# Start of a linear-attention kernel: rows of x first, K of two token tiles as Wk lands, V of tile 1 in its own period

**Trace summary.** One profiled execution on the slowest core, in us unless ns is written; L12 is line 12 of the kernel. 1 busy time (PEld: TensorE's weight loads), 2 busy tenths in 40 slices (PEclk: granted clock), 3 DMA queues, 4 the chain that ended last, 5 costly groups with the idle time before them and its releaser, 6 DMA issues.

```text
span 1592.9 us, 27895 instructions; the slowest of 8 cores (1586.7 to 1592.9 us)
## 1 busy us (share of the span) xinstructions
PE 1526.9 (96%) x8304; PEld 695.3 (44%) x8304; DVE 798.4 (50%) x1389; ACT 947.4 (59%) x1721; POOL 63.8 (4%) x82
## 2 busy tenths in 40 slices
PE   4876999999999999999999999999999999999998
PEld 2433555555555555552444444444444444444333
DVE  4463766666666665246444444444434443444332
ACT  4434555555555555566666666666666666666671
POOL 2000000000000000000000000000000000000000
PEclk9888999999999999999999999999999999999999
DMA  9938544444444443233232233223322331232121
GB/s 175 266 93 185 160 146 146 146 147 146 146 147 146 146 146 114 66 75 106 73 113 87 86 113 113 79 94 111 116 71 95 113 120 62 105 113 93 56 90 66
DMA packets 71837, 186.05 MB, mean 117 GB/s; under 512 B 8432, under 2 KB 16624, under 8 KB 69904
## 3 DMA queue, kind: packets, MB, share of 16 engines
q1 hardware_dynamic: 43408, 108.09, 21.0%
q0 software_dynamic: 28288, 76.19, 17.5%
HBM read 142.95 MB, written 50.39 MB: 121 GB/s over the span
## 4 chain that ended last, share of the span: by engine, by line
PE 91%; DMA 3%; DVE 2%; ACT 2%; issue 1%; SPq 0%; DVEq 0%; ACTq 0%
PE ps L603 14%; PE ps L608 14%; PE ps L460 14%; PE ps L503 14%; PE ps L453 13%; PE ps L577 7%; PE ps L427 6%; PE ps L559 4%; PE ps L405 4%; DMA rows_scratch<-rr 2%; DMA xtok<-x_rows 1%; DVE stat L729 1%; DVE stat L645 0%; PE ps L523 0%; ACT kp L953 0%
## 5 line engine op out<-in xcount | busy, mean ns | idle before, releaser
L892 ACT ACTIVATE kp<-ps 128x512 bf16<-128x512 f32 x512 | 271.5, 598 | 195.9 <-PE ps L405 195.8
L829 DVE TENSOR_TENSOR vaug<-ps,rb 64x512 bf16<-64x512 f32 x256 | 175.7, 686 | 261.9 <-ACT rb L968 261.4
L963 ACT ACTIVATE rb<-ps 64x512 f32<-64x512 f32 x256 | 151.4, 592 | 225.9 <-PE ps L577 225.6
L460 PE MATMUL ps<-W,xn 128*128 128x512 bf16 x1024 | 266.0, 385 | 14.2 <-DVE vaug L695 14.2
L953 ACT ACTIVATE kp<-ps 128x512 bf16<-128x512 f32 x512 | 264.3, 602 | 6.0 <-PE ps L559 3.0
L453 PE MATMUL ps<-xn,W 128*128 128x512 bf16 x1024 | 264.0, 384 | 0.4 <-DVE xn L746 0.4
L608 PE MATMUL ps<-vaug,W 128*128 128x512 bf16 x1024 | 262.2, 380 | 0.0
L427 PE MATMUL ps<-kp,vaug 128*128 128x256 bf16 x1024 | 196.3, 274 | 9.3 <-DVE ctxacc L710 8.7
L577 PE MATMUL ps<-kp,xtok 128*128 128x512 bf16 x512 | 193.6, 380 | 6.2 <-DVE vaug L829 6.1
L968 ACT ACTIVATE rb<-rb 64x512 f32<-64x512 f32 x256 | 160.8, 628 | 39.6 <-ACT rb L963 3.4
L850 DVE SCALAR_TENSOR_TENSOR ctxacc<-ps,bsum_sb,xb 128x512 f32<-128x512 f32 x128 | 96.2, 751 | 148.7 <-PE ps L608 148.7
(11 more groups left out here) (58 smaller groups left out, 998.4 us busy)
## 6 DMA issues: line engine op xcount, KB each, us to landing
xb<-xT POOLq DMA_DIRECT2D x16, 2048.0 KB, 14.0
outT<-ctxacc SPq DMA_DIRECT2D x128, 256.0 KB, 2.0
xtok<-x_rows SPq DMA_DIRECT2D x14, 2048.0 KB, 12.5
xb<-xT SPq DMA_DIRECT2D x28, 1024.0 KB, 17.7
xn_scratch<-xn POOLq DMA_DIRECT2D x32, 512.0 KB, 5.7
xn<-xn_scratch POOLq DMA_DIRECT2D x8, 1024.0 KB, 9.4
vaug<-xn_scratch POOLq DMA_DIRECT2D x8, 1024.0 KB, 9.5
rb<-rows_scratch SPq DMA_DIRECT2D x14, 512.0 KB, 6.5
```

The costliest lines, as they stand in the source:

```text
L460: mm = pe.matmul(A[g % 2][:], xnb[s % 2][:, dc, 128 * tc:128 * (tc + 1)], W2[:, dc, 512 * vh:512 * (vh + 1)], start=(dc == 0), stop=(dc == 7))
L829: ve.tensor_mul(yT[t % 2][sl, h // 2, :], NUM[H % 2][sl, :], rb[sl, 2 + (H // 2) % 2, :]).then_inc(v_y, 1)
L892: ac.activation(kp[n % 8][:], KF[n % 4][:], AF.Exp).then_inc(a_kp, 1)
L963: ac.activation(rb[o:o + 64, (H // 2) % 2, :], NUM[H % 2][64 - o:128 - o, :], AF.Ln, bias=1e-6).then_inc(a_ln, 1)
```

**Starting point.**

| what | value |
|---|---|
| time, three runs | 1595.03, 1768.16 (median) and 1881.43 us |
| profiled execution: its own time / span of its slowest core | 1594.43 us / 1592.9 us |
| TensorE busy | 1526.9 us, 96% of the span |
| TensorE's share of the chain that ended last | 91% |
| first K matmul, first V matmul, first step of period 1 | 20.74, 49.03, 64.26 us |
| first steps of periods 2 and 3 | 117.90 and 173.80 us |
| distance of two key feature steps later on (eight to a period) | 4.975 us |
| row write / row broadcast / xtok load, issue to landing, median of 200 to 600 us | 2.1 / 6.5 / 12.5 us |
| one V eviction of VectorE, two instructions | 0.76 us |
| one statistics instruction, one apply instruction (two to a chunk) | 0.69 us each |

**Computes.**

```python
xn = _layernorm(x, axis=-1)
# linear attention of xn
q = (x @ Wq + bq).reshape(b, n, H, DH)          # x stands for xn here
k = (x @ Wk + bk).reshape(b, n, H, DH)
v = (x @ Wv + bv).reshape(b, n, H, DH)
q_prime = jnp.exp(jnp.einsum('bnhd,df->bnhf', q, wq_feat))
k_prime = jnp.exp(jnp.einsum('bnhd,df->bnhf', k, wk_feat))
k_sum = k_prime.sum(axis=1)
D_inv = 1.0 / (jnp.einsum('bnhf,bhf->bnh', q_prime, k_sum) + 1e-06)
context = jnp.einsum('bnhf,bnhd->bhfd', k_prime, v)
out = jnp.einsum('bnhf,bhfd,bnh->bnhd', q_prime, context, D_inv)
out = out.reshape(b, n, H * DH) @ Wproj + bproj
# low-rank corrected dense layer of xn
ffn = xn @ W.T + b + (xn @ V_r) @ C.T
x = x + out + ffn
```

**Patch.** Rows of tiles 0 and 1 are both loaded at once, ahead of Wk, and Wv follows Wk without a wait. TensorE computes K of both tiles block by block of Wk, then V of tile 0; V of tile 1 is spread over period 1, which has no K any more. The statistics of the first tiles are pipelined over rows, with the mean step of one row group after the statistics of the next. The loads of tile 3 stand behind the row broadcast of tile 2, Wq is loaded with tile 5, and the statistics, row and apply steps of tiles 2 to 4 move to other places.

```diff
--- before.py
+++ after.py
@@ -102,6 +102,16 @@
         if dense_before(s, u) < at <= dense_before(s, u + 1):
             out.append((g, kind, oc))
     return out
+
+
+
+FIRST_K = [(0, 0), (0, 1), (1, 0), (1, 1), (0, 2), (1, 2), (0, 3), (1, 3)]
+
+
+def first_k(q):
+
+    t, b = FIRST_K[q // 2]
+    return t, 2 * b + q % 2
 
 
 def xn_count(t, c):
@@ -274,26 +284,14 @@
 
             first_rows(0)
             sp.dma_start(cstf[:], d_cstf).then_inc(cf_in, 16)
-
-            sp.wait_ge(wk_in[2], 16)
             first_rows(1)
+
             sp.wait_ge(wv_in[2], 16)
             token_rows(2)
             sp.wait_ge(a_px, 4)
             x_tile(2)
-            def next_loads(t):
-                if t + 1 < NT:
-                    sp.wait_ge(v_st, t - 1)
-                    token_rows(t + 1)
-                    if t == 2:
-                        sp.wait_ge(a_px, 8)
-                    else:
-                        sp.wait_ge(v_xn, xn_count(t - 1, 7))
-                    x_tile(t + 1)
-
             for t in range(2, NT):
-                if t == 2:
-                    next_loads(t)
+
 
                 sp.wait_ge(v_rr, t - 1)
                 sp.dma_start(d_rows[t].rearrange("k (p j) -> p k j", p=128),
@@ -304,8 +302,14 @@
                 sp.dma_start(rb[:, 2 * (t % 2):2 * (t % 2) + 2, :],
                              d_rows[t:t + 1, :, :].to_broadcast([128, 2, T])).then_inc(
                     rb_in[t % 2], 16)
-                if t > 2:
-                    next_loads(t)
+                if t + 1 < NT:
+                    sp.wait_ge(v_st, t - 1)
+                    token_rows(t + 1)
+                    if t == 2:
+                        sp.wait_ge(a_px, 8)
+                    else:
+                        sp.wait_ge(v_xn, xn_count(t - 1, 7))
+                    x_tile(t + 1)
 
             for i in range(2):
                 sp.wait_ge(v_xn, xn_count(14 + i, 7))
@@ -348,7 +352,6 @@
             for b in range(4):
                 load_block(W1, d_wk, b, wk_in[b])
             gp.dma_start(bvb[:], d_bv.to_broadcast([128, D])).then_inc(bv_in, 16)
-            gp.wait_ge(xr_in[1][1], 16)
             for b in range(4):
                 load_block(W2, d_wv, b, wv_in[b])
             gp.dma_start(cstb[:, 0:1024], d_cstb[:, 0:1024]).then_inc(cb_in, 16)
@@ -360,7 +363,7 @@
                     gp.dma_start(feature_major(d_xn, t, half),
                                  xnb[t % 2][:, 4 * half:4 * half + 4, :]).then_inc(
                         xn_out[t % 2], 16)
-                if t == 2:
+                if t == 5:
                     gp.dma_start(low[:], d_low).then_inc(low_in, 16)
                     load_w(W3, d_wq, 0, 8, wq_in)
 
@@ -393,7 +396,7 @@
 
 
                 s, p = P // 8, P % 8
-                pe.wait_ge(a_kt, P + 1)
+                pe.wait_ge(a_kt, 16 if P < 16 else P + 1)
                 if P >= 1:
                     pe.wait_ge(a_kp, 4 * P)
                 if P == 0:
@@ -430,18 +433,20 @@
                                    start=(tc == 0), stop=(tc == 3))
                 mm.then_inc(p_cx, 1)
 
-            def kv_matmuls(s, g, half):
-
-                if half == 0:
-                    if g == 0 and s:
-                        pe.wait_ge(v_va, 8 * s - 1)
-                    elif g == 1 and s:
-                        pe.wait_ge(v_va, 8 * s)
-                    elif 2 <= g <= 9:
+            def kv_matmuls(s, g, dc0, dc1):
+
+                if dc0 == 0:
+                    if g <= 1 and s >= 2:
+                        pe.wait_ge(v_va, 8 * s - 1 + g)
+                    elif 2 <= g <= 9 and s >= 2:
                         pe.wait_ge(a_kt, 8 * s + g - 1)
+                    elif g in (8, 9) and s == 0:
+                        pe.wait_ge(a_kt, 7 + g)
+                    elif g in (8, 9) and s == 1:
+                        pe.wait_ge(v_va, g - 1)
                     elif g >= 10:
                         pe.wait_ge(v_va, 8 * s + g - 9)
-                for dc in range(4 * half, 4 * half + 4):
+                for dc in range(dc0, dc1):
                     if g == 0:
                         if s < 2 and dc % 4 >= 2:
                             pe.wait_ge(a_xn, 2 * s + dc // 4 + 1)
@@ -460,7 +465,7 @@
                         mm = pe.matmul(A[g % 2][:], xnb[s % 2][:, dc, 128 * tc:128 * (tc + 1)],
                                        W2[:, dc, 512 * vh:512 * (vh + 1)],
                                        start=(dc == 0), stop=(dc == 7))
-                if half == 1:
+                if dc1 == 8:
                     mm.then_inc(p_k if g < 8 else p_v, 1)
 
             def first_transposes(t):
@@ -482,16 +487,25 @@
 
 
             first_transposes(0)
-            for s in range(NT):
+            for q in range(16):
+                if q == 4:
+                    first_transposes(1)
+                if q >= 2:
+                    pe.wait_ge(a_kt, q - 1)
+                kv_matmuls(*first_k(q), 0, 8)
+            for g in range(8, 16):
+                kv_matmuls(0, g, 0, 8)
+            for s in range(1, NT):
                 for i in range(32):
                     n = 32 * (s - 1) + i
-                    if s == 0 and i == 16:
-                        first_transposes(1)
                     if s == 1 and i == 0:
                         pe.wait_ge(cb_in, 16)
-                    if s >= 1 and i % 4 == 0:
+                    if i % 4 == 0:
                         k_features(n // 4)
-                    kv_matmuls(s, i // 2, i % 2)
+                    if s == 1:
+                        kv_matmuls(1, 8 + i // 4, 2 * (i % 4), 2 * (i % 4) + 2)
+                    else:
+                        kv_matmuls(s, i // 2, 4 * (i % 2), 4 * (i % 2) + 4)
                     if n >= 4:
                         context(n)
 
@@ -718,27 +732,29 @@
                 ve.memset(v2[:, :, 0, 64:128], 1.0).then_inc(v_ones, 1)
                 ve.memset(v2[:, :, 1, 0:64], 1.0).then_inc(v_ones, 1)
 
-            def first_stats(t):
-
-                for j in range(4):
-                    n = 4 * t + j
-                    ve.wait_ge(xr_in[t][j], 16)
-                    if t == 1:
-                        ve.wait_ge(v_pa, j + 1)
-                    for half in range(2):
-                        ve.bn_stats(stat[:, j, 6 * half:6 * half + 6],
-                                    xr[t][:, j, 512 * half:512 * (half + 1)]).then_inc(v_pb, 1)
-                    ve.wait_ge(v_pb, 2 * n + 2)
-                    if t == 1:
-                        ve.wait_ge(v_pm, j + 1)
-                        ve.wait_ge(a_pl, j + 1)
-                    ve.bn_aggr(mv[:, j, :], stat[:, j, :]).then_inc(v_pa, 1)
-                    ve.wait_ge(v_pa, n + 1)
-                    ve.tensor_scalar_add(mv[:, j, 1:2], mv[:, j, 1:2], 1e-5).then_inc(v_pe, 1)
-                    ve.wait_ge(a_pr, n + 1)
-                    ve.scalar_tensor_tensor(rr[t][:, 1, j:j + 1], mv[:, j, 0:1], -1.0,
-                                            rr[t][:, 0, j:j + 1], ALU.mult,
-                                            ALU.mult).then_inc(v_pm, 1)
+            def first_stats(t, j):
+
+                n = 4 * t + j
+                ve.wait_ge(xr_in[t][j], 16)
+                if t == 1:
+                    ve.wait_ge(v_pa, j + 1)
+                for half in range(2):
+                    ve.bn_stats(stat[:, j, 6 * half:6 * half + 6],
+                                xr[t][:, j, 512 * half:512 * (half + 1)]).then_inc(v_pb, 1)
+                ve.wait_ge(v_pb, 2 * n + 2)
+                if t == 1:
+                    ve.wait_ge(v_pm, j + 1)
+                    ve.wait_ge(a_pl, j + 1)
+                ve.bn_aggr(mv[:, j, :], stat[:, j, :]).then_inc(v_pa, 1)
+                ve.wait_ge(v_pa, n + 1)
+                ve.tensor_scalar_add(mv[:, j, 1:2], mv[:, j, 1:2], 1e-5).then_inc(v_pe, 1)
+
+            def first_mean(t, j):
+
+                ve.wait_ge(a_pr, 4 * t + j + 1)
+                ve.scalar_tensor_tensor(rr[t][:, 1, j:j + 1], mv[:, j, 0:1], -1.0,
+                                        rr[t][:, 0, j:j + 1], ALU.mult,
+                                        ALU.mult).then_inc(v_pm, 1)
 
             def first_xn(t):
                 for i in (0, 2):
@@ -747,46 +763,54 @@
                                    KF[i][:].bitcast(BF16)).then_inc(v_xn, 1)
 
             ones(0)
-            first_stats(0)
-            first_xn(0)
+            for t in range(2):
+                for j in range(4):
+                    first_stats(t, j)
+                    if t == 1 and j == 0:
+                        first_xn(0)
+                    if j >= 1:
+                        first_mean(t, j - 1)
+                first_mean(t, 3)
+            first_xn(1)
             ones(1)
             ve.wait_ge(cf_in, 16)
             ve.tensor_add(bsum_sb[:], cstf[:, 16:24], cstf[:, 24:32]).then_inc(v_bs, 1)
-            first_stats(1)
-            first_xn(1)
             for g in range(8):
                 v_out(0, g)
```

(122 more changed lines are left out.)

**Estimate beforehand.** TensorE was taken as the bound, nearly without waits from 173.8 us, so only the start could gain: 38 us less about 10 given back, 28 us off 1594.4, giving 1566 us, range 1552 to 1583.

**Effect.** The edit saved 0.93% of the run time.

The changed kernel takes 1580.71 us (median of five runs) against 1595.03 us (median of five) for the kernel before. By these medians it is 14.3 us or 0.9% faster. The ratio is 0.9907 with a 95% interval of 0.9893 to 0.9921; it and every time and ratio of the experiments leave out the runs in which the cores of one die had a lower clock (here 1718.36 and 1731.33 us after, 1768.16 and 1881.43 us before). The profiled execution took 1579.37 us.

A forecast was written before the change was run, and what follows sets the result against it.

The forecast's parts named there:

- From 173.8 us on nothing can be gained; all lies in the start.: Old kernel from 173.8 us: TensorE works with hardly a wait, so the change can return only what the start loses.
- Period 1 begins at about 68 us.: Start: from 20.7 us, K of tiles 0 and 1 about 31 us, V of tile 0 about 14, last x rows 2.
- Period 1 takes 26 us and 2 more for VectorE.: Period 1 without K's 64 matmuls (13.8 us): 26 us plus 2 for VectorE; period 2 starts at 96 instead of 117.9.
- Row write of tile 2 a few microseconds.: Row write of tile 2, 17.61 us in the old kernel behind tile 3's loads, should fall to a few microseconds.
- Period 2 ends 5 or 6 us late, by a late xtok of tile 4 and a crowded VectorE.: Period 2: xtok of tile 4 issued near 107, landing near 120; crowded VectorE ends near 142, 5 or 6 us behind TensorE.
- Period 3 loses 5 to 8 us, booked with 4 to 5 in the sum.: Period 3: xtok of tile 5 late like tile 4's, for 5 to 8 us; about 10 us given back in all.
- The other side: Wk slowed by 4 MB of x, 15 us lost in each late period, 1600 us.: Strongest counter-case: x ahead of Wk makes K wait for weights; late periods each lose 15 us to VectorE and half clock: 1600 us.

**Why the prediction was right in direction and too large in size.**

The prediction was 1566 us (1552 to 1583); measured are 1580.7. It forecast a gain of 28 us and 14.3 came. The measured time is inside the range, near its slow end.

Period s is the part of the first pass in which TensorE computes K and V of tile s, 512 tokens (in period 1 of the changed kernel V alone). A period of K and V without waits lasts 39.8 us. The main cause of what was measured: the change takes 26 us out of the start and periods 1 and 2, but the copy of x that VectorE needs for the statistics (xtok, one buffer, 2 MB, 13 us from issue to landing) is issued only 18 us earlier for tile 5, at 153.3 instead of 171.2 us. Period 3 then waits for it, which costs 9.6 us. With a second place for that copy the same kernel took 1568.3 us instead of 1580.7, and the wait was gone. Most of the gain that is left comes from the loads and not from the new K and V order. With only the load order of tile 3 and the place of Wq changed the old kernel took 1577.8 us against 1595.5. With everything of the change but these two parts (x first, K of two tiles, V of tile 1 in its own period, the new places of VectorE's steps) it took 1602.2 against 1598.2.

Step by step:

- *"From 173.8 us on nothing can be gained; all lies in the start."* Right. The old kernel's period 3 has no wait, and from period 4 on the distance of the two kernels changes only by the 1.7 us that a row write beside Wq costs.
- *Period 1 begins at about 68 us.* It began at 69.1. K started at 22.6 instead of 20.7, as the first block of Wk landed later beside x of tile 1, and 128 K and 64 V matmuls followed, with 1.0 us of waits, the transposes and a first stretch of slow matmuls between them.
- *Period 1 takes 26 us and 2 more for VectorE.* It took 31.4: this term was 3.4 us too small. The statistics of tile 2 sit between the last V evictions of tile 0, and ScalarE takes their inverse deviation ahead of its third key exponential; TensorE waited 3.42 us for that and then ran at half clock (0.52 from 75 to 81 us).
- *Row write of tile 2 a few microseconds.* Right: 17.6 us became less than 2 (issued at 74.16, the broadcast behind it at 75.77).
- *Period 2 ends 5 or 6 us late, by a late xtok of tile 4 and a crowded VectorE.* The mechanism and almost the size: xtok of tile 4 was issued at 113.3 and landed at 126.1 (forecast 107 and 120), and period 2 was 7.4 us over its 39.8. VectorE was busy 32.7 of 47.2 us. With the second place for the copy period 2 was 43.2 us, so 4.0 of the 7.4 us belonged to the late load.
- *Period 3 loses 5 to 8 us, booked with 4 to 5 in the sum.* The two losses as named, 5 to 6 and 5 to 8 us, add up to 10 to 14 us, and the sum took the lowest. This is the term that was mis-sized most. VectorE stood 13.4 us for xtok of tile 5, TensorE 4.3 us behind it; then came 4 us at half clock and a VectorE with its apply, statistics and evictions still to do. It cost 9.6 us. The slow clock (2.3 us) and the make-up work (2.9 us) behind the late load came to more than TensorE's wait for it (4.3 us).
- *Wq with tile 5* had no term of its own in the sum. The sum took the row write of tile 3 as short, and the move of Wq is what made it so. It is worth 8.1 us: with Wq (2 MB) back at tile 2 the changed kernel took 1588.4 us, 0.9958 instead of 0.9907 of the time before, because the 4 KB row write of tile 3 then took 11.0 instead of 2.7 us. At tile 5 it still collides with one row write (9.6 us), and there 1.7 us are lost.
- *The other side: Wk slowed by 4 MB of x, 15 us lost in each late period, 1600 us.* TensorE waited 4.1 us for the first Wk block and never for a later one. The loss was 5.4, 7.4 and 9.6 us in periods 1, 2 and 3.

The terms 1.1, 3.4, 1.9 and 5.1 us (start, period 1, period 2, period 3, measured less forecast) add up to 11.5 us, the distance of the forecast start of period 4 (185.6) from the measured one (197.1).

What stays open: whether the copy of x could have come in time from the one buffer. The copy of tile 3 landed at 88.5 us and its statistics began at 103.8, and in period 3 the apply steps stood for 7 us behind a statistics step whose load was late, with their own broadcast there. Other places for these steps were not tried. It is also open whether x first is worth its 9 us once nothing waits for xtok any more. The kernel with a second xtok place was 9.5 us faster than the one with the load parts alone (1568.3 against 1577.8), but the old K and V order was not tried with the second place, so a part of that may belong to the place and not to x first.

**What to carry to other kernels.**

When a change lets the bottleneck engine start earlier, look for the loop of load, statistics, row write, broadcast and next load that runs through a single buffer, and write down in absolute time when each load can be issued: if that time doesn't move, the engine only arrives early. Here the changed kernel reached period 3 9 us ahead of the old kernel with only its loads moved, and was level with it (197.1 and 196.5 us) one period later. Keep large transfers away from the small DMA on which such a loop hangs, on its own queue and on others. Price a wait of some microseconds with the half-clock matmuls and the make-up work behind it: 4.3 us of waiting cost 9.6 us here.

**What the runs showed of the hardware.**

A 4 KB write that took 2.7 us in the changed kernel took 11.0 us while a 2 MB load ran on another engine's queue, and 17.6 us in the kernel before, behind 4 MB of x loads on its own queue. In the changed kernel TensorE's granted clock fell to 0.50 after a wait of 4.33 us and to 0.52 after one of 3.42 us. It stayed at 1.00 in period 2 over one wait of 2.81 us and three of 0.8 to 0.9 us within the next 15 us. Such a wait alone does not tell what comes: in the kernel before the granted clock was 0.50 from 158 to 160 us, after a wait of 2.96 us.
